# Two scatter targets, gathers ahead of scatters, gate scores batch by batch, and a new order of the lead-in, in a six-layer decoder kernel

### Which function is being tuned?

```python
x = x + ssm(layernorm(x))                      # diagonal complex recurrence
x = x + cross_attention_0(layernorm(x), ctx)   # 16 heads of 8
x = x + hashed_experts(layernorm(x))           # softmax, argmax, one of 8 matrices per row
x = x + sign_attention(layernorm(x))           # causal, sigmoid weights
x = x + cross_attention_1(layernorm(x), ctx, mask)
x = x + mixture(layernorm(x))

def mixture(x):                                # n = 2048 rows, e = 8 experts
    scores = (x_flat @ Wg.T).T
    top_vals, token_idx = top_k(scores, n // e)      # each expert takes 256 rows
    token_w = softmax(top_vals)
    xg = x_flat[token_idx]
    h = silu(xg @ W1.T) * (xg @ W3.T)
    y = (h @ W2.T) * token_w
    return zeros.at[token_idx].add(y)
```

### What was edited?

There are five parts. The scatters of odd experts add into a second buffer in device memory, odd_sum, which is filled with zeros beforehand and added to the output by one transfer at the end; a scatter waits for the last but one expert. All sixteen gathers are issued before the first scatter. The multiplications that make the row-placing tiles are spread over three engines. The transposes and the gate products of the mixture are made for each batch as its normed rows come, and VectorE sums them up. The steps of the lead-in, the early starts of each kind of item and some halves of the work banks in PSUM (the table SPOT, not shown) are new; the wait for the bias rows moves from VectorE to ScalarE.

```diff
-    ssm_stats=-62, ssm_norm=-59, ssm_apply=-59, ssm_turn=-55, ssm_copy=-56, ssm_drive=-53, ssm_mul=-53,
-    ssm_scan0=-51, ssm_scan1=-51, ssm_decay=-48, ssm_read=-45, ssm_add=-45, ssm_stats2=-44,
-    q_norm=-43, q_apply=-39, q_turn=-36, q_copy=-36, q_mm=-35, q_raw=-35, q_split=-34, q_store=-30, q_load=-27,
-    ctx_load=-51, ctx_turn=-44, ctx_copy=-42, kv_mm=-41, kv_copy=-41, k_split=-36, k_store=-33, k_load=-30,
...
+    ssm_stats=-62, ssm_norm=-59, ssm_apply=-58, ssm_turn=-55, ssm_copy=-56, ssm_drive=-53, ssm_mul=-53,
+    ssm_scan0=-52, ssm_scan1=-51, ssm_decay=-49, ssm_read=-45, ssm_add=-45, ssm_stats2=-45,
+    q_norm=-42, q_apply=-39, q_turn=-36, q_copy=-36, q_mm=-35, q_raw=-35, q_split=-34, q_store=-30, q_load=-24,
+    ctx_load=-48, ctx_turn=-45, ctx_copy=-43, kv_mm=-41, kv_copy=-41, k_split=-36, k_store=-31, k_load=-29,
...
-    moe_norm=158, moe_apply=165,
-    small_read=-52, rows_store=-30, rows_wait=-25, mask_bits=26, mask_turn=32, mask_bias=35,
+    moe_norm=157, moe_apply=160, moe_turn=163, moe_copy=163, moe_gate=169, moe_sum=169,
+    small_read=-52, rows_store=-30, mask_bits=26, mask_turn=29, mask_bias=33,
...
-EARLY = {1: 8, 2: 4}
+EARLY = dict(ssm=(0, 5, 2), ctx=(0, 7, 5), k=(0, 6, 5), q=(0, 6, 4))
...
-def due_early(step, first, count):
-    return tuple(i for i in range(count) if step == first + SLOT * i - EARLY.get(i, 0))
+def due_early(step, item, kind, count):
+    early = EARLY[kind]
+    return tuple(i for i in range(count) if step == AT[item] + SLOT * i - (early[i] if i < len(early) else 0))
...
+        odd_sum = dram("odd_sum", (B * S, D), F32)
...
-        AHEAD_E = 5
+        AHEAD_E = E
+
+        TP = 9
...
                     sp.wait_ge(kv_psum, SLOTS)
                     sp.dma_start(w1n[:, :, :], a["L1_ffn_W1"].rearrange("e (t p) c -> p (e t) c", p=P)).then_inc(ld_moe, 16)
                     sp.dma_start(w3n[:, :, :], a["L1_ffn_W3"].rearrange("e (t p) c -> p (e t) c", p=P)).then_inc(ld_moe, 16)
+                    sp.dma_start(odd_sum.rearrange("(p r) (h d) -> p (r h) d", p=P, h=2),
+                                 wg_pad[:, 0:64].unsqueeze(1).to_broadcast([P, 32, 64])).then_inc(rows_out, 16)
                     sp.dma_start(w2n[:, :, :], a["L1_ffn_W2"].rearrange("e c h -> c e h")).then_inc(ld_moe, 16)
+            sp.wait_ge(pick_ready, 6)
...
             def scatter(e):
                 pool.wait_ge(y_ready, e + 1)
-                if e > 0:
-
-                    pool.wait_ge(scattered[0], 16 * e)
-                    pool.wait_ge(scattered[1], 16 * e)
+
+                wait(pool, scattered[e % 2], 32 * (e // 2))
                 for i in range(2):
                     k = 2 * e + i
-                    pool.indirect_dma_start(out=out.rearrange("b s d -> (b s) d"),
+                    pool.indirect_dma_start(out=(out.rearrange("b s d -> (b s) d"), odd_sum)[e % 2],
                                             out_offset=bass.IndirectOffsetOnAxis(ap=ids[:, k:k + 1], axis=0),
                                             in_=ysc[e % 2][:, i, :], in_offset=None, compute_op=ALU.add,
-                                            ).then_inc(scattered[i], 16)
+                                            ).then_inc(scattered[e % 2], 16)
 
             pool.wait_ge(hot_low_ready, 1)
-            tt(place[:, 1, :, :].rearrange("p (c e) k -> p c (e k)", e=E),
-               hot_low.rearrange("p (c e) k -> p c (e k)", e=E),
-               tilec[:, :].unsqueeze(2).to_broadcast([P, NT, E * 16]), ALU.mult).then_inc(hot_tiles, 1)
-            pool.wait_ge(rows_out, 32)
+            tt(place[:, 1, 0:E * TP, :].rearrange("p (c e) k -> p c (e k)", e=E),
+               hot_low[:, 0:E * TP, :].rearrange("p (c e) k -> p c (e k)", e=E),
+               tilec[:, 0:TP].unsqueeze(2).to_broadcast([P, TP, E * 16]), ALU.mult).then_inc(hot_tiles, 1)
+            pool.wait_ge(rows_out, 48)
             pool.wait_ge(ids_ready, 16)
             for e in range(AHEAD_E):
                 gather(e)
...
                 scatter(e)
                 if e + AHEAD_E < E:
                     gather(e + AHEAD_E)
+            pool.wait_ge(scattered[0], 16 * E)
+            pool.wait_ge(scattered[1], 16 * E)
+            pool.dma_start(out.rearrange("b (r s) d -> (b r) (s d)", r=16), odd_sum.rearrange("(a s) d -> a (s d)", a=128),
+                           accum_op=ALU.add, max_dma_last_dim=8192).then_inc(merged, 16)
 
         @block.scalar
         def _(act):
...
 
             for step in range(FIRST, END):
+                if step == 0:
+
+                    act.wait_ge(rows_ld, 48)
                 if 0 <= step < NTILE:
                     exps(step)
...
                     norm_apply(NMOE, b, z6s(b))
-
-            for j in range(4):
-                act.wait_ge(zT6_psum, j + 1)
-                copy(zT6[:, 4 * j:4 * j + 4, :], banks[j][:, :]).then_inc(zT6_ready, 1)
+                for b in due(step, AT["moe_copy"], B):
+                    wait(act, y_psum[NMOE], b - 1)
+                    z_turned(NMOE, b, z6T[b % 2], spot("moe_turn"))
+
             act.wait_ge(nm_ready, 1)
             act.activation(ex[:, :], sc[:, :], ACT.Exp, bias=g[:, 2:3]).then_inc(gate_exp, 1)
             for i in range(len(turn_moe)):
                 act.wait_ge(moe_turned, i + 1)
                 copy(turn_moe[i][1], turn_bank(i)[:, :].rearrange("p (k n) -> p k n", n=P)).then_inc(moe_wT, 1)
+            act.wait_ge(hot_low_ready, 1)
+            act.activation(place[:, 0, :, :], hot_low, ACT.Copy, scale=tokp[:, 0:1]).then_inc(hot_tiles, 1)
+
...
+
+
+            def gate(b):
+                pe.wait_ge(zT_ready[NMOE], b + 1)
+                ps = take("moe_gate", sc_ready, b + 1)
+                for t in range(2):
+                    c = E * (2 * b + t)
+                    ins = mm(ps[:, 0:P], wg_pad[:, 120 - c:248 - c], z6T[b % 2][:, P * t:P * t + P],
+                             start=(t == 0), stop=(t == 1))
+                ins.then_inc(y_psum[NMOE], 1)
 
...
-
-            pe.wait_ge(z_ready[NMOE], B)
+                for b in due(step, AT["moe_turn"], B):
+                    z_turn(NMOE, b, z6s(b), "moe_turn")
+                for b in due(step, AT["moe_gate"], B):
+                    gate(b)
+
             pe.wait_ge(pool_late, 2)
-            for j in range(4):
-                for k in range(4):
-                    ins = tr(banks[j][:, P * k:P * k + P], z6[:, 4 * j + k, :], ident[:, :])
-                ins.then_inc(zT6_psum, 1)
-            for c in range(NT):
-                if c % 4 == 0:
-                    pe.wait_ge(zT6_ready, c // 4 + 1)
-                ins = mm(o_ps[:, 0:P], wg_pad[:, 120 - E * c:248 - E * c], zT6[:, c, :], start=(c == 0), stop=(c == NT - 1))
-            ins.then_inc(pick_psum, 1)
-
             pe.wait_ge(pick_ready, 1)
...
+
+            def gate_sum(b):
+                dve.wait_ge(y_psum[NMOE], b + 1)
+                ps = spot("moe_gate")[:, 0:P]
+                if b == 0:
+                    ins = dve.tensor_copy(sc[:, :], ps)
+                else:
+                    dve.wait_ge(sc_ready, b)
+                    ins = tt(sc[:, :], sc[:, :], ps, ALU.add)
+                ins.then_inc(sc_ready, 1)
+
             for step in range(FIRST, END):
...
-                if step == AT["rows_wait"]:
-
-                    dve.wait_ge(rows_ld, 48)
...
                 ts(shifted[:, k, :], digits[:, :], b, None, ALU.logical_shift_left)
+            dve.wait_ge(sc_ready, B)
+            dve.tensor_reduce(g[:, 0:1], sc[:, :], AX.X, ALU.max).then_inc(pick_ready, 1)
             dve.wait_ge(pick_psum, 1)
-            link(dve.tensor_copy(sc[:, :], o_ps[:, 0:P]))
-            dve.tensor_reduce(g[:, 0:1], sc[:, :], AX.X, ALU.max).then_inc(pick_ready, 1)
-            dve.wait_ge(pick_psum, 2)
             link(dve.tensor_reduce(m8[0:1, 0:E], t_ps[0:1, 0:P].rearrange("p (c e) -> p e c", e=E), AX.X, ALU.max))
             ts(m8[0:1, P:2 * P].rearrange("p (c e) -> p c e", e=E), m8[0:1, 0:E].unsqueeze(1).to_broadcast([1, NT, E]),
                -1.0, None, ALU.mult).then_inc(pick_ready, 1)
...
             dve.wait_ge(hot_low_ready, 1)
-            ts(place[:, 0, :, :], hot_low, tokp[:, 0:1], None, ALU.mult).then_inc(hot_tiles, 1)
-            dve.wait_ge(id_psum, 1)
+            tt(place[:, 1, E * TP:P, :].rearrange("p (c e) k -> p c (e k)", e=E),
+               hot_low[:, E * TP:P, :].rearrange("p (c e) k -> p c (e k)", e=E),
+               tilec[:, TP:NT].unsqueeze(2).to_broadcast([P, NT - TP, E * 16]), ALU.mult).then_inc(hot_tiles, 1)
+            dve.wait_ge(pick_psum, 6)
...
                 if e >= 2:
-                    dve.wait_ge(scattered[0], 16 * (e - 1))
-                    dve.wait_ge(scattered[1], 16 * (e - 1))
+                    dve.wait_ge(scattered[e % 2], 32 * (e // 2))
```

(123 more changed lines are left out.)

### What did one profiled run look like?

One profiled execution on the slowest core, in us unless ns is written; L12 is line 12 of the kernel. 1 busy time (PEld: TensorE's weight loads), 2 busy tenths in 40 slices (PEclk: granted clock), 3 DMA queues, 4 the chain that ended last, 5 costly groups with the idle time before them and its releaser, 6 DMA issues.

```text
span 581.8 us, 10896 instructions
## 1 busy us (share of the span) xinstructions
PE 442.3 (76%) x3622; PEld 258.7 (44%) x3622; DVE 372.4 (64%) x1424; ACT 275.5 (47%) x648; POOL 280.4 (48%) x546
## 2 busy tenths in 40 slices
PE   2465888887888988989999999999995762228760
PEld 2243443443564655646464545443332641217650
DVE  6933776788869687796969676668613387705330
ACT  3122236777738577575747466667673330002110
POOL 8156434564446767466565665554201000345854
PEclk9999999999989999999999999999998755559785
DMA  7015241343241423414141322328000400011222
GB/s 186 9 30 151 75 100 35 88 119 107 74 125 30 119 58 92 124 54 119 31 118 50 100 57 56 101 70 249 25 3 2 144 2 0 0 29 32 42 23 22
DMA packets 50791, 41.47 MB, mean 71 GB/s; under 512 B 5976, under 2 KB 45360, under 8 KB 50736
## 3 DMA queue, kind: packets, MB, share of 16 engines
q1 hardware_dynamic: 46742, 38.41, 23.7%
q0 software_dynamic: 2816, 2.10, 2.7%
q10 hardware_dynamic: 1178, 0.27, 0.2%
HBM read 24.60 MB, written 15.77 MB: 69 GB/s over the span
## 4 chain that ended last, share of the span: by engine, by line
PE 44%; DVE 28%; POOL 8%; issue 6%; DMA 6%; ACT 4%; SPq 2%; POOLq 0%; DVEq 0%; ACTq 0%
PE pv_ps L1077 7%; PE st_ps L1062 6%; DVE mx L1447 5%; PE work_ps L1142 5%; PE st_ps L1058 4%; DMA out<-zT_all,ids 3%; DVE junk L1451 3%; PE score_ps L1039 3%; POOL out L698 2%; PE work_ps L992 2%; DVE ei L1585 2%; PE work_ps L977 2%; DVE zm L1505 1%; PE work_ps L1007 1%; ACT probs_all L797 1%
## 5 line engine op out<-in xcount | busy, mean ns | idle before, releaser
L797 ACT ACTIVATE probs_all<-st_ps 128x512 f32<-128x512 f32 x256 | 147.8, 594 | 39.9 <-PE st_ps L1062 37.7
L1451 DVE CUSTOM_DVE_ANT_0 junk<-score_ps,mask 128x256 bf16<-128x256 f32 x256 | 94.2, 417 | 38.7 <-PE score_ps L1039 38.3
L1039 PE MATMUL score_ps<-stk_all 48*128 48x256 bf16 x512 | 100.3, 290 | 12.0 <-DVE mx L1447 9.4
L1447 DVE TENSOR_REDUCE mx<-score_ps 128x2 f32<-128x512 f32 x128 | 83.8, 680 | 27.7 <-PE score_ps L1039 26.8
L1062 PE MATMUL st_ps<-stk_all 51*128 51x256 bf16 x512 | 93.6, 278 | 7.8 <-ACT probs_all L797 7.0
L1077 PE MATMUL pv_ps<-probs_all,vx 128*18 128x256 f32 x1024 | 69.3, 390 | 0.0
L1062 PEld LDWEIGHTS st_ps<-stk_all 51*128 51x128 bf16 x512 | 32.3, 95 | 60.3 <-issue 38.8
L1058 PE MATMUL st_ps<-mbias,identb 128*128 128x512 bf16 x128 | 49.5, 387 | 2.0 <-ACT probs_all L797 0.8
L1039 PEld LDWEIGHTS score_ps<-stk_all 48*128 48x128 bf16 x512 | 32.0, 97 | 30.2 <-DVE mx L1447 21.7
L585 POOL TENSOR_SCALAR shift<-mv_all 128x2 f32<-128x2 f32 x40 | 9.5, 239 | 70.0 <-DVE mv_all L1326 69.4
L1077 PEld LDWEIGHTS pv_ps<-probs_all,vx 128*18 128x18 f32 x1024 | 24.1, 98 | 24.9 <-issue 9.4
(11 more groups left out here) (326 smaller groups left out, 952.1 us busy)
## 6 DMA issues: line engine op xcount, KB each, us to landing
stk_all<-kscr SPq DMA_DIRECT2D x32, 192.0 KB
stk_all<-qscr SPq DMA_DIRECT2D x32, 192.0 KB
hotw<-hotscr SPq DMA_DIRECT2D x8, 512.0 KB, 4.3
kscr<-kparts SPq DMA_DIRECT2D x16, 192.0 KB, 2.1
qscr<-qparts SPq DMA_DIRECT2D x16, 192.0 KB, 2.1
kscr<-kparts SPq DMA_DIRECT2D x16, 128.0 KB, 2.1
qscr<-qparts SPq DMA_DIRECT2D x16, 128.0 KB, 2.1
ctx_in<-in_ctx SPq DMA_DIRECT2D x8, 128.0 KB, 3.4
```

The costliest lines, as they stand in the source:

```text
L797: act.activation(probs[n % 12][:, :, :], st_ps[n % 2][:, :], ACT.Exp, scale=SCALE).then_inc(exp_done, 1)
L1039: ins = mm(score_ps[n % 2][:, S * i:S * i + S], qst[k % 3][r0:r0 + MROW, t, P * qt:P * qt + P], kst[k % 3][r0:r0 + MROW, t, :], start=True ...
L1447: dve.tensor_reduce(mx[k % 2][:, qt, 2 * pair:2 * pair + 2], s2, AX.X, ALU.max).then_inc(s_maxed, 1)
L1451: ins = dve.tensor_tensor_reduce(junk[m % 2][:, i, :], s2[:, i, :], mask[:, qt, :], 1.0, -3.0e38, ALU.mult, ALU.max, mx[k % 2][:, qt, h:h ...
```

### How fast was the old version?

| what | before |
| --- | --- |
| time, median of 3 runs (lowest to highest) | 580.6 us (578.14 to 583.35) |
| the profiled execution, its time and its span | 583.59 us, 581.8 us |
| busy: PE, DVE, ACT, POOL (share of the span) | 76%, 64%, 47%, 48% |
| lead-in, 0 to 86 us: PE busy, DVE busy | 51.90 us, 51.45 us |
| first slots, 86 to 262 us: PE busy | 151.20 of 176 us |
| masked slots, 262 to 434 us: PE busy | 166.28 of 172 us |
| scatters, 531.4 to 581.8 us: POOL busy | 31.27 of 50.4 us |

### Faster or slower?

The kernel now needs 2.0% more time.

The changed kernel takes 593.03 us (median; 591.06 to 596.21), the kernel before 581.98 us (median of four executions, the three known before among them): a ratio of 1.0204 with a 95% interval of 1.0168 to 1.024. It is 2% slower, where 574 us had been forecast.

What follows compares the result with a forecast made beforehand. The prediction saw four places with different limits, with GpSimd's scatters setting the time at the end. Its terms, -4 -3 -1 -2 +3, summed to about -7 us: 574 us, in 564 to 584.

Steps and rivals of the forecast that it cites:

- five terms: Whole kernel: scatters with merge -4, row-placing stage -3, gate products -1, lead-in order -2, zero fill +3; about -7 us.
- the new order of the steps: Lead-in, where VectorE and TensorE alternated before: the new order was put at -2 us, a guess.
- The fill of the second target: DMA queue ahead of the maxima TensorE waits for: 1 MB costs about 5.2 us, perhaps partly hidden, +3.
- The end: Kernel's end: last scatter issued 13 us earlier, adding the second target takes 9 us, net -4.
- The row placing: Row-placing stage: half of the 4.03 us multiplication moves to ScalarE, losing about 3 us.
- The gates beside the slots: Closing transposes and gate products shrink to one batch, -6; some six batches in masked slots cost +5; net -1.
- The forecast's own rival: Fill in 256-byte pieces delays the maxima 10 us, merge takes 15: 587 us; chance of slower 0.14.

### Why was the prediction wrong?

It forecast 574 us and a faster kernel; the change made it 2% slower. The sum had five terms.

**The main cause of the measured time is the new order of the steps, which was put at -2 us as a guess about the lead-in.** With the order alone the kernel takes 591.12 us against 580.83 us before, 10 us more. Two kernels that have the same gates, fill and end, and differ in the order alone, take 574.25 us with the old and 587.55 us with the new. This step of the prediction failed twice. It gave a size, and a sign, with no row behind it: with the lead-in's part of the order alone the kernel took 593.67 us against 579.70 us before, 14 us more. And it looked at the lead-in only, although the same table moves the items beside the slots, where TensorE is busy 166 of 172 us and any wait of it counts.

One item there was tested by itself: the output of the sign attention, with its addition and statistics, placed two steps later. GpSimd takes the norm of these rows before it splits the next slot's maxima, so the split came late and TensorE waited for it (3.1 us over 56 of the 256 tiles, 0.4 us before); behind two of these three waits, of 1.5 and 0.9 us, its clock was granted at 1.2 instead of 2.4 GHz for 3.4 us. That stage took 85.5 instead of 79.6 us. With these three steps put back it took 79.4 us, and the kernel 583.34 us instead of 591.12. In the changed kernel itself the same wait is 2.1 us and no fall follows it in that stage; with the fill already moved, the three steps put back brought it from 588.30 to 583.83 us. The Trainium skill, "TensorE: Matmul & The Clock Gate", section "HAM oscillation — how this bites in real kernels", describes a kernel that loses time to such falls because it waits for transfers; here single waits of 1.5 and 0.9 us, for another engine, were followed by one.

**The fill of the second target, put at +3, cost 4.7 us in the changed kernel and 9.4 us by itself.** The mechanism was seen rightly: the maxima that TensorE waits for stand behind it in SyncE's queue. The wait grew from 0.7 to 5.3 us. What was left out is the clock, which then stayed at half for about 10 us in a stage that is full of TensorE's work. In the trace of the changed kernel this is the largest loss in one place: the 16 tiles from 216 on took 25.6 instead of 17.2 us. With the fill issued behind the maxima the kernel took 588.30 instead of 593.03 us. The Trainium skill, "DMA: Bandwidth & Descriptors", section "Queues, rings and completion order", says that descriptors on one ring are consumed in the order of the ring; the trace agrees as far as it goes: the maxima were issued at 413.12 us and landed at 419.08 us, 4 us after the fill (issued at 404.43 us, 10.6 us to landing) and together with the weight load (issued at 407.96 us, 11.2 us to landing), both of which stood before them.

**The end, put at -4, gained 5.4 us.** From VectorE's last step on the row numbers to the end it is 66.2 instead of 71.6 us. GpSimd has 16 gathers and 16 scatters back to back, as forecast, and the added transfer took 9.9 us from the last landing to the end, where 9 had been estimated. This is the one term that a run confirmed alone: with the end changed and nothing else, the row placing included, the kernel takes 574.25 us, 6.6 us less than before. That this is the forecast's figure is chance: that kernel has neither the new order nor the gates beside the slots.

**The row placing, put at -3, gained 1.1 us** (7.5 instead of 8.6 us from the first one-hot tile to the products). The term did not follow from its own row: half of a 4.03 us multiplication is 2.0 us, not 3. Nor is it what the diff does: the whole of that multiplication moves to ScalarE, and VectorE takes over 7/16 of GpSimd's, another form of instruction, which took 2.93 us against 4.03 us for the whole of the one it gave away.

**The gates beside the slots, put at -1, gained nothing clear of the noise.** Put back behind the last slot they made the changed kernel 595.39 instead of 593.03 us, and with the fill moved 587.55 instead of 588.30 us. Placed beside the slots they shorten the end by about 3 us, where 6 had been put (134.7 instead of 137.4 us from the last exponential to the end, with the fill moved); in the slots they take TensorE's time, put at 5, which is busy 4.4 us longer there (334.0 instead of 329.6 us from the first to the last exponential).

The order by itself cost 10.3 us and the fill 4.7, and the end gave back 6.6; that comes to 8.4 of the 11 us measured. The terms do not add exactly: with the fill issued behind the maxima and the three steps put back in the changed kernel, it takes 583.83 us, still 0.65% above the kernel before. In that kernel the mixture's transposes wait in the slots for a work bank that the sign attention's output, now placed right in front of them, still holds (1.8 us over 56 tiles), so one wait took the place of another. Whether it would have been faster without the gates, or with another bank for them, was not tried. Why the rest of the order costs time stays open: the lead-in's part with the old slot steps took 593.67 us, with three waits and falls of the clock between tiles 88 and 128, which took 71.8 us, but 62.4 us with the full order alone. The forecast's own rival, 587 us through a delay of the maxima by 10 us and an added transfer of 15 us, saw the right queue but not the main cause: the wait grew by 4.6 us, and the transfer took 9.9.

### What carries over to other kernels?

In a program whose engines go through fixed lists, a step moved by two changes what stands in front of what on every engine that reads the result; before it is called free, follow the item to the next engine's list and see which item behind it someone waits for. A transfer that nobody waits for still delays those behind it in its queue, so put bulk fills behind the last small load that gates the busiest engine. And test the parts of a change by themselves: here one part was worth 6.6 us and stayed hidden under two others that together cost more.

### What did the runs show of the hardware that was not expected?

Short waits were dear twice over. With the lead-in's order alone, three waits of TensorE of 1.0 to 1.5 us were each followed, within about 2 us, by 6.8 us at half clock. Tiles 88 to 128 took 10.7 us more than in the kernel with the end alone, of which only 1.7 us were idle time. Not every such wait was followed by a fall: in the changed kernel one of 1.2 us, among tiles 160 to 216, was not.

The clock shown for a lead-in can mislead. The page of the kernel before gives full clock from the start, but the first change that the trace records is at 92.0 us. The same eight products, from the chain of waits of the kernel before (start us, us, what):

```profile
30.49 2.06 PE work_ps L992 x8
...
104.16 1.10 PE work_ps L992 x8
```

At 30 us they take nearly twice the time of 104 us. And at 67 us four score tiles took 1.03 us in both kernels, while the changed kernel's record shows half clock there. So the lead-in of the kernel before ran at half clock too, and the lower mean clock of the changed kernel (0.859 against 0.908) is mostly a record that starts earlier, at 33.7 us: the 47.8 us at half clock from 43.9 us on, which the other record lacks, make 0.041 of the 0.049.
